# Layer 2 of a routed network: order of the last scatters, the first tile table and batch 2's expert choice

### Which function is being tuned?

```python
def _L0_ffn_ref(x, W1, W2, Wr):          # 8 experts, 512 hidden, top 2
    logits = jnp.einsum('btd,ed->bte', x, Wr)
    probs = jax.nn.softmax(logits / TEMPERATURE, axis=-1)
    topk_vals, topk_idx = jax.lax.top_k(probs, TOPK)
    router_weights = topk_vals / topk_vals.sum(-1, keepdims=True)
    one_hot = jax.nn.one_hot(topk_idx, E, dtype=x.dtype)
    gate = jnp.einsum('btk,btke->bte', router_weights, one_hot)
    h = jax.nn.silu(jnp.einsum('btd,efd->btef', x, W1))
    y = jnp.einsum('btef,edf->bted', h, W2)
    return jnp.einsum('bte,bted->btd', gate, y)
...
x = x + _L0_attn_b_ref(_layernorm(x, axis=-1), ...)
x = x + _L0_ffn_ref(_layernorm(x, axis=-1), L0_ffn_W1, L0_ffn_W2, L0_ffn_Wr)
```

### What was edited?

In `send_back`, layer 2 (`f` is 1) sent its first group of four tiles and then scattered batch 3; now it scatters batch 3 first. Layer 1 (`f` is 0) did so already and is as it was. In VectorE's program the first table of layer 2 is made right after the variance of batch 2 and ahead of its normalising, and batch 2's `route_choose` stands ahead of batch 3's variance.

```diff
             def send_back(f):
                 for y, tiles in enumerate(YGROUPS):
                     n = f * len(YGROUPS) + y
-                    if y == f:
+                    if y == 0:
                         dispatch(f, B - 1)
...
             b_output(B - 2)
             b_variance_out(B - 2)
+            route_table(1, 0)
             route_normalised(1, B - 2)
             route_split(1, B - 2)
             b_output(B - 1)
-            route_table(1, 0)
+            route_choose(1, B - 2)
             b_variance_out(B - 1)
-            route_choose(1, B - 2)
             route_place(1, B - 2)
             route_normalised(1, B - 1)
             route_split(1, B - 1)
             experts(1)
```

### What does the profiler show before the change?

How to read it: one execution, slowest core, us unless ns; L and a number is a source line. 1 busy time by engine, 2 the same in 40 slices (tenths; PEclk the granted TensorE clock), 3 DMA queues, 4 the chain that set the end, 5 groups by cost and what they waited for, 6 DMA issues and landing times.

```text
span 465.4 us, 15581 instructions
## 1 busy us (share of the span) xinstructions
PE 373.6 (80%) x5778; PEld 326.2 (70%) x5778; DVE 238.6 (51%) x914; ACT 233.2 (50%) x538; POOL 184.4 (40%) x195
## 2 busy tenths in 40 slices
PE   0878799999999795996999980689983899599940
PEld 0457788698689674695999970477773799599840
DVE  5467768569768747485112103556877742121105
ACT  8668675856755471451545440567641335155420
POOL 5400120020042571075775573110275627654660
PEclk9999899999999899797999995599986599899985
DMA  8748698797764111013332115000011221331118
GB/s 278 312 124 299 200 302 272 209 301 219 236 204 173 32 47 45 1 48 77 100 99 65 33 45 167 14 0 1 8 53 50 74 60 60 103 97 45 32 30 270
DMA packets 51641, 55.67 MB, mean 120 GB/s; under 512 B 6347, under 2 KB 40275, under 8 KB 51314
## 3 DMA queue, kind: packets, MB, share of 16 engines
q1 hardware_dynamic: 47026, 46.18, 32.8%
q0 software_dynamic: 4544, 8.50, 5.6%
HBM read 23.29 MB, written 31.10 MB: 117 GB/s over the span
## 4 chain that ended last, share of the span: by engine, by line
PE 61%; DVE 11%; DMA 7%; issue 7%; ACT 5%; POOL 4%; SPq 4%; POOLq 0%; DVEq 0%; ACTq 0%
PE PS L840 14%; PE PS L567 10%; PE PS L671 5%; PE PS L823 4%; PE PS L825 3%; PE PS L824 3%; PE PS L571 3%; PE PS L650 3%; PE PS L656 2%; PE PS L623 2%; PE PS L1011 2%; DMA QKM<-YY 2%; PE PS L797 2%; POOL XS L514 2%; ACT PF L1266 2%
## 5 line engine op out<-in xcount | busy, mean ns | idle before, releaser
L526 POOL DMA_INDIRECT YY<-HYS,ID x78 | 76.7, 983 | 51.2 <-ACT HYS L1228 31.7
L840 PE MATMUL PS<-WB,HYS 128*128 x624 | 90.7, 291 | 0.0
L446 POOL TENSOR_TENSOR SM<-VE,NHALF 128x4 f32<-128x4 f32 x24 | 25.2, 1050 | 157.9 <-DVE VE L1340 145.6
L1211 ACT ACTIVATE HYS<-PS 128x512 f32<-128x512 f32 x78 | 46.8, 600 | 70.1 <-PE PS L825 67.5
L514 POOL DMA_INDIRECT XS<-W1R,SLOT x64 | 63.6, 994 | 41.9 <-DVE SLOT L1510 24.4
L840 PEld LDWEIGHTS PS<-WB,HYS 128*128 128x128 f32 x624 | 78.8, 199 | 1.1
L823 PE MATMUL PS<-QKM,WA 128*128 128x128 bf16 x312 | 61.4, 226 | 2.5 <-DVE QKM L1652 1.8
L825 PE MATMUL PS<-QKM,WA 128*128 128x128 bf16 x312 | 61.7, 227 | 0.0
L824 PE MATMUL PS<-QKM,WA 128*128 128x128 bf16 x312 | 61.1, 225 | 0.0
L1652 DVE COPY QKM<-PS 128x1024 bf16<-128x1024 bf16 (+1 forms) x20 | 13.5, 677 | 92.7 <-PE PS L797 85.4
L1393 DVE TENSOR_REDUCE NM<-PS 128x8 bf16<-128x512 f32 x64 | 41.1, 683 | 20.4 <-PE PS L623 17.1
(11 more groups left out here) (191 smaller groups left out, 702.5 us busy)
## 6 DMA issues: line engine op xcount, KB each, us to landing
XS<-SPARE SPq DMA_DIRECT2D x32, 524.0 KB, 5.8
QKM<-XS SPq DMA_DIRECT2D x78, 65.5 KB
QKM<-YY SPq DMA_DIRECT2D x16, 256.0 KB, 4.5
QK<-HLD SPq DMA_DIRECT2D x12, 288.0 KB, 3.7
QKM<-HLD SPq DMA_DIRECT2D x48, 72.0 KB, 2.9
HLD<-HL SPq DMA_DIRECT2D x24, 136.0 KB, 3.2
W1R<-in_W1t SPq DMA_DIRECT2D x1, 2048.0 KB, 13.0
WB<-in_W2t SPq DMA_DIRECT2D x1, 2048.0 KB, 15.8
```

The costliest lines, as they stand in the source:

```text
L526: pool.indirect_dma_start(out=YY[f], out_offset=to, in_=YS[n % NY][:, i, :], in_offset=None, bounds_check=NPAIRS - 1, oob_is_err=False) \
L840: last = mm(o, HF[n % 3][:, k, :], WB[:, e, k, :].rearrange("p o c -> p (o c)"), start=k == 0, stop=k == KF - 1)
L1211: fn(HF[n % 3], PS[:, n % 3, :].rearrange("p (k s) -> p k s", k=KF), ACT.Silu).then_inc(s["f_hf"], 1)
```

### What were the times without the change?

| what | value |
|---|---|
| median of 3 runs | 469.39 us (469.24 to 471.54) |
| profiled execution, its own time | 467.24 us |
| span of the profile | 465.4 us |
| PE busy | 373.6 us (80%) |
| DVE / ACT / POOL busy | 238.6 / 233.2 / 184.4 us |
| PE in the chain that ended last | 61% |

### What was expected?

TensorE was taken to set the pace in layer 2's experts, with one 4.7 us stall. Stall 4.7, clock 1.5 and earlier first tiles 1.2 sum to 7.4 us, 469.4 to 462.0 us, range 459.8 to 465.2.

### Did it help?

The kernel now needs 1.5% less time.

The kernel takes 463.19 us in the median (460.99 to 464.10, 4 runs) against 469.31 us (469.23 to 471.54, 4 runs): so the medians lie 6.1 us apart. The ratio worked out from all runs is 0.9847, 95% interval 0.9818 to 0.9877, which is 7.2 us of the time before (5.8 to 8.5). The forecast was 462.0 us.

What follows compares the result with a forecast made beforehand.

Steps and rivals of the forecast that it cites:

- The main cause: Layer 2's experts: TensorE waits 4.7 us before tile 16 for rows of batch 3's scatters, held behind four sends on GpSimd.
- The scatters would begin as soon as their slots are written, and the pause would go whole: Layer 2, GpSimd: scatters start near 374.3, last issued near 383, 11 us earlier; TensorE's whole 4.7 us before tile 16 go.
- The clock behind the pause: TensorE after its stall before tile 16: granted clock 0.83 of full for 10 us; 1.5 of those 1.7 us regained.
- The later sends would do no harm: Layer 2, GpSimd: first group's sends end 4 us later, absorbed by four result buffers; last sends still paced by TensorE.
- The first tile would start 1.2 us earlier: Layer 2's front: copy of the first turned tiles about 1.2 us earlier, then limited by the arrival of the first rows.
- the overrun of the table: VectorE: table of about 3.1 us overruns a 1.87 us power wait by 1.2 us, shifting batch 3's output as much.
- The choice ahead of the variance would let the power overlap with placing: VectorE: batch 3's power overlaps with placing batch 2, so normalising waits for little; no separate size given.
- The sum: Whole kernel: 4.7 + 1.5 + 1.2 = 7.4 us saved, 469.4 to 462.0 us.

### Why was the prediction right?

Times below that are said to be behind a point count from the start of batch 2's output on VectorE, the last point at which the programs are still the same. A tile's silu is ScalarE's activation of it, and tiles count from 0.

**The main cause.** Four sends of results (about 1.29 us each on GpSimd) stood ahead of batch 3's eight scatters, and those sends had to wait for the first tiles' results. TensorE therefore waited 4.7 us before tile 16 for rows that were not scattered yet. With the scatters first and nothing else changed, the time from tile 14's silu to tile 16's fell from 9.66 to 3.92 us, as with the whole change, and the kernel took 462.4 us against 469.4. With two of the four sends left ahead it was 5.99 us, and TensorE's pause 1.9 us. The prediction named this cause, and it held: from two sends ahead to four, TensorE's pause grew by 2.8 us, 1.4 a send, about the time that a send takes; what came before that was covered by time to spare.

**The scatters would begin as soon as their slots are written, and the pause would go whole.** Right. They begin 0.3 us after the slots, and the last one is issued at 384.2 us instead of 394.7 (11 us earlier was forecast; behind batch 2's output it is 13.3, as the slots too are ready 1.9 us earlier there). About 6.8 us are to spare before tile 16: 20.4 us pass from the first scatter to tile 14's silu, and 13.6 are needed, as the kernel with two sends ahead shows (11.5 us there, and 2.1 lost). The 4.7 us went whole.

**The clock behind the pause, put at 1.5 us.** Right in kind, somewhat high for this pair of traces: 9.66 - 3.92 - 4.7 leaves 1.04 us. In the two traces of the kernel with VectorE's moves alone, which also paused for 4.7 us, the stretch took 10.28 and 10.21 us, so that the clock cost about 1.7 and 1.6 us there. In the first of them it stayed low past tile 16's silu, and tile 17's came 2.36 us behind it, where the other trace has 1.72. How soon the clock comes back differs between executions.

**The later sends would do no harm, the first group ending 4 us later and the last sends paced by TensorE.** No harm is right: the last send starts 6.1 us behind the last tile's silu in every trace. The first group's sends end 2.0 us later behind batch 2's output, not 4. The pace of the last sends is not TensorE's, though. Before and after, GpSimd is idle for 2.2 to 2.9 us ahead of each group of four from about 405 us on, the last time up to 438 us (before) and 434 us (after), and from there the last eleven sends follow each other at 1.28 us without a gap, so that the queue sets the pace once TensorE's results have started the run. Tiles 16 to 38 took 40.67 us instead of 40.21, so 0.46 us of the gain were given back, all of it by tile 21 (9.05 us behind tile 16 instead of 8.55). The five traces without the long pause lie between 40.65 and 40.87 us, the three with it at 40.21, 40.01 and 40.67, the last of which holds the slow clock up to tile 17. Why is open.

**The first tile would start 1.2 us earlier, limited by the arrival of the first rows.** Right in kind, and the size was put too low: the gain is 1.6 us at the first tile's matmul (20.79 to 19.19 us behind batch 2's output) and 1.8 at tile 4's silu. VectorE now waits 1.10 us for the turned rows, and the chain that ended last runs through batch 1's last scatter and the fetch. The term that was mis-sized is the overrun of the table, put at 1.2 us with a shift of batch 3's output by as much, from a table of 3.1 us. The table took 2.8 us: batch 2's normalising ended 0.7 us later (6.44 us behind batch 2's output against 5.76), TensorE waited 0.34 us for it, and batch 3's output moved by 0.1 us, from 8.40 to 8.49.

**The choice ahead of the variance would let the power overlap with placing.** The overlap is there, the wait for the power being 0.34 us, but the choice's place brought nothing to the time. With the choice put back behind the variance and all else kept, tile 4's silu came at 29.84 us against 29.80; with the table put back alone it came at 31.68, as in the kernel before (31.61). Of the two moves on VectorE only the table's counts, as far as one trace of each shows.

**The sum.** Forecast 1.2 + 6.2 = 7.4 us. Behind batch 2's output the traces show 1.7 to 1.8 at the front, 5.7 between tiles 14 and 16, less 0.5: 7.0 us. The times give 7.2 (5.8 to 8.5). The forecast of 462.0 us rested on the right mechanism. That its sum came so near is in part luck: the front was put 0.5 us too low, the pause with its clock 0.5 too high, and 0.5 that was given back was not foreseen.

What stays open: with the two moves on VectorE alone the kernel measured 4.9 us (3.3 to 6.4) and 3.2 us (1.5 to 4.8) faster, where their two traces show 0.3 and 1.2 us from batch 2's output to the last send. The parts also add up to more than the whole by the times (7.4 for the scatters + 3.2 or 4.9, against 7.2), while behind batch 2's output they add up to less (4.95 + 0.3 or 1.2, against 7.0). Part of the latter is that the one trace of the kernel before has its clock back sooner than the two others that paused (9.66 us against 10.2). That trace is also of an execution faster than 23 of 26 others, with a mean granted clock of 0.908 against their median of 0.895, while the two traces of the moves alone are among the slowest of ten each. So how much the moves on VectorE give by themselves is open between the 0.3 us of one trace and the 4.9 us of one set of times; what every trace with the early table shows is tile 4's silu at 29.8 to 30.1 us instead of 31.6 to 31.8.

### What carries over to other kernels?

On a queue worked in program order, put what a later phase waits for ahead of what only has to be done by the end, and check that its inputs are ready before those of the work it overtakes: here the slots were ready 6.6 us before the first results. Reckon a pause from the stretch around it, and count what the clock loses behind it. When a change acts in the last quarter of a program, compare from a point just ahead of it, since the part that didn't change can move by more than the effect, and look where the profiled execution stands among the times of its kernel before taking it for typical.

### What did the runs show of the hardware?

The granted clock fell behind pauses of TensorE of 4.7 us in all three traces that had one, to 0.50 (the level of 1.2 GHz) in rows of one or two microseconds, and it didn't come back equally soon: two-microsecond rows show 1.00 again from 404 us in the kernel before, but from 408 and 406 us in the two with VectorE's moves alone, though work had begun again near 401 us in all three. In the one trace with a pause of 1.9 us it stayed at 1.00. Most indirect scatters on GpSimd show 0.96 us and the next one starts 0.30 us later, 1.27 us in all, and a send shows 0.98 + 0.30 us. Single scatters took up to 1.48 us; their mean over the kernel before is 0.99.
